# A decoder layer with routed experts: GpSimd's packet transfers wait for the scores of their step

### Which function is being tuned?

```python
x = _layernorm(x + _L0_attn_ref(x, qkv_weights))
x = _layernorm(x + _L0_xattn_ref(x, ctx, ctx, Wq, Wk, Wv))
# _L0_ffn_ref
hs = einsum('bsd,ndf->nbsf', x, sw1) + sb1
shared_out = einsum('nbsf,nfd->bsd', _swiglu(hs), sw2) + sb2.sum(0)
probs = softmax(x @ gate_w + gate_b)
topk_probs, topk_idx = top_k(probs, 2)
hr = einsum('bsd,edf->ebsf', x, rw1) + rb1
out_e = einsum('ebsf,efd->ebsd', _swiglu(hr), rw2) + rb2
routed_out = einsum('ebsd,bse->bsd', out_e, cw)
x = _layernorm(x + shared_out + routed_out)
```

### Which lines change?

In GpSimd's step, between the wait for the group's positions and the two transfers, there is now one more wait. `scored` is counted up four times by TensorE at the end of the scores of one sequence, so in step n the wait is for the scores of sequence n, and from step 32 on for all scores.

```diff
                 for t in sent_at(n):
                     eng.wait_ge(pos_set, group_of(t) + 1)
+                    eng.wait_ge(scored, 4 * min(n + 1, B))
                     for j in range(TOPK):
                         eng.indirect_dma_start(sent, bass.IndirectOffsetOnAxis(ap=pos[:, t, j:j + 1], axis=0),
                                                packets[:, t % SLOTS, :], None).then_inc(sent_in[t % SLOTS], 16)
```

### What does the profiler show before the change?

The page is one execution under the profiler, slowest core; times in us unless marked ns, Lnnn a source line. Parts: engine busy times, 40 slices in busy tenths (PEclk is TensorE's granted clock), DMA queues, the critical chain, the costliest instruction groups (busy, mean ns, idle before and its releaser), DMA issues.

```text
span 802.6 us, 20233 instructions
## 1 busy us (share of the span) xinstructions
PE 728.9 (91%) x5972; PEld 542.1 (68%) x5973; DVE 466.0 (58%) x1506; ACT 378.0 (47%) x1105; POOL 322.1 (40%) x451
## 2 busy tenths in 40 slices
PE   7979999999999999999998774999999999999894
PEld 6857888887878787778777531656666666665453
DVE  3543766776757576666766642444444444446985
ACT  0256777776757666666666110333333333322333
POOL 1001322344444353534444662455555555551011
PEclk9988999999999999999999976999999999999998
DMA  8644542232232323232326262522222222218862
GB/s 302 232 149 157 199 159 64 68 85 80 81 103 59 106 62 99 64 98 65 100 83 205 74 198 68 182 82 88 86 85 87 85 85 85 85 66 280 291 241 80
DMA packets 77035, 97.69 MB, mean 122 GB/s; under 512 B 12320, under 2 KB 63264, under 8 KB 75936
## 3 DMA queue, kind: packets, MB, share of 16 engines
q1 hardware_dynamic: 59920, 68.31, 27.3%
q0 software_dynamic: 6816, 19.00, 6.6%
q10 hardware_dynamic: 10224, 9.42, 4.3%
HBM read 60.12 MB, written 36.56 MB: 120 GB/s over the span
## 4 chain that ended last, share of the span: by engine, by line
PE 65%; issue 15%; DVE 6%; SPq 5%; DMA 3%; ACT 2%; another core or an unknown queue 2%; POOL 1%; ACTq 0%; POOLq 0%; DVEq 0%
PE ps L990 16%; PE ps L1001 8%; PE ps L765 5%; PE ps L777 5%; PE ps L740 4%; PE ps L743 3%; PE ps L787 3%; PE ps L855 3%; PE ps L858 3%; PE ps L879 3%; PE ps L976 2%; PE ps L983 2%; DVE products L1252 2%; SPq L479 2%
## 5 line engine op out<-in xcount | busy, mean ns | idle before, releaser
L1079 ACT ACTIVATE prob<-ps,nmax 128x128 f32<-128x128 f32 x512 | 142.7, 387 | 3.4 <-DVE nmax L1242 3.0
L1242 DVE TENSOR_REDUCE nmax<-ps 128x4 f32<-128x512 f32 x128 | 79.5, 684 | 105.0 <-PE ps L765 88.9
L990 PE MATMUL ps<-first_use,xgT 128*128 x284 | 135.5, 600 | 1.5 <-ACT xgT L1173 1.5
L620 POOL TENSOR_TENSOR rot<-products 128x128 f32<-128x128 f32 x128 | 61.0, 498 | 160.3 <-DVE products L1252 159.6
L1086 ACT COPY pT<-ps 128x512 f32<-128x512 f32 x128 | 77.9, 609 | 64.3 <-PE ps L777 50.5
L1460 DVE TENSOR_TENSOR hid<-ps,attn_only 128x512 f32<-128x512 f32 x71 | 49.1, 692 | 90.9 <-PE ps L990 89.8
L669 POOL TENSOR_TENSOR gate_h<-hid,sil 128x256 f32<-128x256 f32 x71 | 50.8, 715 | 97.4 <-DVE result_row L1473 82.6
L1173 ACT COPY xgT<-ps 128x256 f32<-128x256 f32 x71 | 26.4, 372 | 129.8 <-PE ps L976 126.5
L777 PE MATMUL ps<-tf,prob 128*128 128x128 f32 x512 | 80.5, 280 | 6.8 <-ACT pT L1086 6.7
L990 PEld LDWEIGHTS ps<-first_use,xgT 128*128 128x128 f32 x284 | 54.2, 192 | 40.5 <-issue 37.0
L672 POOL DMA_INDIRECT back<-yg,result_row x71 | 71.5, 1007 | 13.7 <-issue 12.4
(11 more groups left out here) (133 smaller groups left out, 1313.7 us busy)
## 6 DMA issues: line engine op xcount, KB each, us to landing
xg<-sent ACTq DMA_DIRECT2D x68, 129.5 KB
first_use<-back SPq DMA_DIRECT2D x8, 1024.0 KB, 7.9
k_dram<-first_use SPq DMA_DIRECT2D x4, 1024.0 KB, 4.3
attn_only<-in_x_turned SPq DMA_DIRECT2D x32, 128.0 KB
attn_only<-k_dram SPq DMA_DIRECT2D x256, 16.0 KB
attn_only<-in_x SPq DMA_DIRECT2D x32, 128.0 KB, 2.2
attn_only<-in_ctx SPq DMA_DIRECT2D x32, 128.0 KB, 2.2
first_use<-in_L_ffn_rw SPq DMA_DIRECT2D x8, 512.0 KB, 5.0
```

Of the source, the lines that this page charges most:

```text
L620: eng.tensor_tensor(rot[:, t % 2, m + e, :], ra[:, t % 2, m + e, :], rb[:, t % 2, m + 1 - e, :], ALU.add).then_inc(done, 1)
L990: mm = eng.matmul(ps[:, r, :], xgT[:, r, c, :], rw1_sb[:, bass.ds(e * (DC * 2 * FFN) + c * 2 * FFN, 2 * FFN)], start=(c == 0), stop=(c == ...
L1079: ins = eng.activation(prob[:, t % 2, 4 * u + n, :], SCORE[u][:, n * P:(n + 1) * P], ACT.Exp, bias=nmax[:, t % 2, 4 * u + n:4 * u + n + 1])
L1242: eng.tensor_reduce(nmax[:, t % 2, 4 * u:4 * u + 4], SCORE[u].rearrange("p (h j) -> p h j", j=P), AX_X, ALU.max, negate=True).then_inc(max ...
```

### How long did it take before?

| what | value |
|---|---|
| median of 3 runs | 807.95 us (801.38 to 808.18) |
| the profiled execution: its time | 804.4 us |
| the profiled execution: its span | 802.6 us |
| PE (TensorE matmul) busy | 728.9 us, 91% |
| DVE (VectorE) busy | 466.0 us, 58% |
| ACT (ScalarE) busy | 378.0 us, 47% |
| POOL (GpSimd) busy | 322.1 us, 40% |
| L638, the packet transfers: 64, busy | 63.4 us, 991 ns each |
| mean granted TensorE clock | 0.975 |

### What was predicted before the run?

TensorE was taken to set the pace, each step also hanging on ScalarE's first copy of turned probabilities. Delays of 13.4 + 5.3 = 18.7 us, about 2 perhaps absorbed, made 807.95 + 17 = 825 us, range 790 to 834.

### Faster or slower?

Change in run time: -3.9%.

The changed kernel took 773.67 us (median of 4, 771.81 to 777.15) against 808.07 us of the kernel before (median of 4); the ratio is 0.9605, 95% interval 0.955 to 0.966. It is 3.95% faster, and lies outside the predicted range of 790 to 834 us.

The account below looks back on a forecast made before the run.

Parts of the forecast that it names:

- the step hangs on ScalarE's first copy of the turned probabilities: Attention steps: from this copy to the next step's first matmul take 8.58 us, so delaying the copy should delay the step.
- the transfers hold the others up where they stood: Late-position step: VectorE's maxima and ScalarE's copy start only 0.66 and 0.71 us after the second packet transfer ends.
- I take the hold to move with the transfers: Steps 12 to 31: copy 0.89 us later in fifteen usual steps, 1.07 us in five late ones; 18.7 us in all.
- the transfers would start 0.3 us behind the scores: Late step: transfers start at 328.55, estimated from the gap between two transfers, and end 2.3 us later at 330.85.
- the scores take 1.17 us when undisturbed: Usual step: TensorE's scores, begun at 313.52, end near 314.7, so the transfers run from 315.0 to 317.3.
- The way to the other side, 773 us: Maxima and copy released before transfers hold anything, copy 1.8 and 1.6 us earlier, up to 35 us; faster by over 1%: 0.27.

### Why was the prediction wrong?

A step is counted here from TensorE's first matmul of the values; the values take 1.1 us, the scores of the step follow, and each is 32 short matmuls. The main cause of the measured outcome: GpSimd's packet transfers, issued while TensorE ran these, held the releases of ScalarE and VectorE and stretched the scores themselves; behind the scores the same transfers hold next to nothing. In 20 steps this was worth 13.03 − 11.47 = 1.57 us each, 31.4 us, the whole difference of the spans (31.3 us).

- **That the step hangs on ScalarE's first copy of the turned probabilities: right.** The copy moved from 4.4 to 2.81 us into the step, 1.6 us, and the step fell by 1.57 us.
- **That the transfers hold the others up where they stood: right.** With transfers absent a step takes 11.43 us, with them in the old place 13.03.
- **"I take the hold to move with the transfers": this step failed, and all of the sum stood on it.** The prediction called the reason of the hold open and then priced it as a property of the transfers alone: the copy 1.07 us later in the steps whose positions come late, 0.89 us in the others. Shown against it: behind the scores the copy was on time, 2.81 us into the step in all 20 steps; and with the transfers at the very same place, 1.4 us into the step, cutting the scores from 32 matmuls to 8 brought the copy from 4.4 to 2.14 us, which is 2.81 less the 0.67 us of the matmuls left out. The +1.07 and +0.89 us a step came out as −1.6.
- **That the transfers would start 0.3 us behind the scores:** they started 0.9 us behind (299.89 against 298.98). For the copy it didn't matter: with two plain additions of GpSimd ahead of them they started 0.4 us behind the scores, and the copy still started at 2.81 us. A reciprocal of VectorE was then 0.43 to 0.52 us late in 6 of the 20 steps, which is the nearest that any run came to the predicted hold behind the scores.
- **That the scores take 1.17 us when undisturbed: right.** In the step that the prediction read they ran from 313.53 to 316.50, 2.97 us; in most usual steps it was 2.7. That step was the longest of the 20, with the copy at 4.60 us where the other usual steps have 4.3 to 4.4.

```profile
313.53 1.06 PE L765 MATMUL ps<-attn_only 32*128 32x128 f32 x8
...
315.55 0.95 PE L765 MATMUL ps<-attn_only 32*128 32x128 f32 x19 [0.24 <-issue]
```

- **The way to the other side, 773 us:** that maxima and copy are released before the transfers begin to hold anything. Its time was that of the measurement (773.67), and the copy's early release came as it said. It got a chance of 0.27. It took the hold still to exist but to come too late to matter; in fact a reciprocal that VectorE needed while the second transfer was being issued was released on time.

What in the old profile could have told: the kernel before has steps where transfers run without scores. In step 32 VectorE stood waiting through the transfers (431.35 to 433.65) and was released at 433.57, 0.63 us after the start of the matmuls that it needed, as without a hold. The second part has 71 more indirect transfers of 1.0 us, from 507.6 to 721.2 us, and no wait there is put down to "remote". A hold that is there in step 24, where the maxima waited 3.24 us, and not in step 32 isn't tied to the transfers alone; TensorE runs scores in the one and none in the other.

Two rivals were taken out by runs. SyncE's loads of the keys, which started with the transfers in each step, are not the partner: held back behind the scores, they left the time at 808.89 us (ratio 0.999), and laid over the moved transfers they left them harmless. And it isn't GpSimd's work as such: two additions of 1.03 us in the old place left the step at 11.57 us.

What stays open is the link in the chip between an indirect transfer, its issue or the data it moves, and TensorE's short matmuls. The runs show when it happens (a start as late as 0.28 us before the scores end), not through what; whether it is their number in a microsecond (32 matmuls and 32 weight loads in 1.1 us), their 32 rows or columns, or their running side by side was not tried. Nor was a transfer of another kind from GpSimd. Whether the matmuls of the values alone bring the hold about isn't parted from the scores. And the late reciprocals show that a smaller hold can come with neither under the transfer; what decides there is open too.

### What carries over to other kernels?

Where a wait in the trace is ended by "remote" and another engine is issuing indirect transfers at that time, compare the same transfers in stretches where TensorE does something else, before you price the delay as theirs alone. A queue that has slack can be made to wait on purpose: one wait on a semaphore that already existed, in front of transfers that nothing needed soon, gave 4% here. Try the borders of the free stretch too: 1.2 us earlier, behind the values, the gain was 1.0% instead of 3.95%.

### What did the runs show of the hardware that was not expected?

- The hold outlasts the overlap: with the transfers begun 0.28 us before the end of the scores, it kept ScalarE waiting until 305.23, 0.53 us behind the end of a second transfer (304.70) that overlapped no short matmul. With one transfer early and the other behind the scores it ended 0.46 us behind the early one.
- TensorE itself is held in the midst of independent matmuls, the scores under early transfers: groups of 0.51 us with gaps of 0.24 us that the trace puts down to "issue", where undisturbed ones take 1.17 us for all 32.
- VectorE's small addition `picks` took 1.04 us under the plain addition of GpSimd that was put in the transfers' old place, ending with it (298.85 and 298.80), and 0.19 us in the kernel before. The Trainium skill, page "SBUF — State Buffer", section "Who interferes with whom", states that a VectorE instruction with two SBUF inputs contends with a GpSimd instruction that reads SBUF; this trace agrees. The same section has it that "PE and ACT never wait on anyone" for these ports. In this case ScalarE's copy started 2.1 us late under two GpSimd transfers, so something other than these ports must carry that hold, or the rule is too wide; the runs don't tell which.
- GpSimd, idle in a wait, began its transfer 0.76 us later than VectorE began its maxima on the same semaphore (299.89 against 299.13).
